# Two-layer block with experts: five gathers ahead of the scatters, a different grouping of expert outputs into planes, and a tail summed on TensorE

**Profile.** The page is one execution under the profiler, slowest core; times in us unless marked ns, Lnnn a source line. Parts: engine busy times, 40 slices in busy tenths (PEclk is TensorE's granted clock), DMA queues, the critical chain, the costliest instruction groups (busy, mean ns, idle before and its releaser), DMA issues.

```text
span 382.2 us, 6496 instructions
## 1 busy us (share of the span) xinstructions
PE 311.8 (82%) x1843; PEld 220.5 (58%) x1843; DVE 266.2 (70%) x832; ACT 167.6 (44%) x417; POOL 242.5 (63%) x297
## 2 busy tenths in 40 slices
PE   3997999997588998789999998989689669852930
PEld 1885878886434555667777666656356436551410
DVE  4853577675877777747676698887758629779393
ACT  1661677675257995144444443423424224100074
POOL 3426478777424552477787787877878777763185
PEclk9996999999569999699999999999999969985995
DMA  8980123332239999645455494949669485977516
GB/s 242 320 361 21 57 71 112 110 110 83 97 38 343 403 402 406 240 118 143 134 150 130 142 318 137 332 108 305 165 199 289 92 260 182 402 244 244 193 40 180
DMA packets 48622, 75.69 MB, mean 198 GB/s; under 512 B 12816, under 2 KB 32272, under 8 KB 48592
## 3 DMA queue, kind: packets, MB, share of 16 engines
q1 hardware_dynamic: 41440, 65.55, 49.7%
q0 software_dynamic: 6784, 8.92, 10.7%
q10 hardware_dynamic: 368, 0.86, 0.7%
HBM read 41.50 MB, written 29.62 MB: 186 GB/s over the span
## 4 chain that ended last, share of the span: by engine, by line
PE 39%; POOL 26%; issue 17%; DVE 9%; DMA 5%; ACT 2%; POOLq 1%; ACTq 0%; DVEq 0%
POOL ffn_plane L660 9%; POOL xg L640 8%; PE bank L989 6%; PE bank L879 4%; PE bank L904 3%; PE bank L907 3%; PE bank L965 3%; PE bank L966 3%; PE bank L967 3%; PE bank L1035 2%; DMA xg<-token_table,idx 2%; PE bank L745 2%; POOL xr L582 2%; DMA ffn_plane<-eo,place 2%; POOL xr L587 2%
## 5 line engine op out<-in xcount | busy, mean ns | idle before, releaser
L660 POOL DMA_INDIRECT ffn_plane<-eo,place x64 | 80.7, 1261 | 23.1 <-issue 18.0
L640 POOL DMA_INDIRECT xg<-token_table,idx x64 | 65.7, 1027 | 23.7 <-issue 18.0
L1196 ACT ACTIVATE gelu<-bank 128x512 f32<-128x512 f32 x64 | 38.2, 597 | 86.2 <-PE bank L967 80.7
L989 PE MATMUL bank<-w_down,hid 128*128 128x128 f32 x512 | 61.8, 280 | 9.4 <-issue 9.4
L989 PEld LDWEIGHTS bank<-w_down,hid 128*128 128x128 f32 x512 | 60.8, 196 | 13.6 <-issue 12.2
L1602 DVE TENSOR_TENSOR hid<-gelu,bank 128x512 f32<-128x512 f32 x64 | 43.6, 683 | 16.8 <-PE bank L967 16.8
L965 PE MATMUL bank<-xgT_hi,w_gu_hi 128*128 128x512 f16 x128 | 49.2, 385 | 1.6 <-DVE xgT_lo L1576 1.6
L966 PE MATMUL bank<-xgT_lo,w_gu_hi 128*128 128x512 f16 x128 | 49.1, 383 | 0.0
L967 PE MATMUL bank<-xgT_hi,w_gu_lo 128*128 128x512 f16 x128 | 49.0, 383 | 0.0
L1222 ACT ACTIVATE xn<-bank,fin_less,fin_rstd 128x128 f32<-128x128 f32 x32 | 11.7, 464 | 32.9 <-POOL fin_less L685 32.9
L1553 DVE TENSOR_TENSOR xn<-xn,xT 128x512 f32<-128x512 f32 x40 | 24.9, 686 | 0.0
(11 more groups left out here) (255 smaller groups left out, 697.7 us busy)
## 6 DMA issues: line engine op xcount, KB each, us to landing
ffn_plane<-hid SPq DMA_DIRECT2D x20, 1024.0 KB, 14.0
xT<-ffn_plane SPq DMA_DIRECT2D x20, 512.0 KB, 6.5
early<-ffn_plane SPq DMA_DIRECT2D x18, 512.0 KB, 6.6
w_gu<-in_w_experts SPq DMA_DIRECT2D x16, 512.0 KB, 7.8
w_down<-in_w_experts SPq DMA_DIRECT2D x16, 256.0 KB, 3.2
x_sb<-in_x SPq DMA_DIRECT2D x8, 256.0 KB, 5.2
xT_now<-xT SPq DMA_DIRECT2D x16, 128.0 KB, 2.0
token_table<-xr SPq DMA_DIRECT2D x16, 128.0 KB, 1.9
```

The source lines that it names most:

```text
L640: nc.gpsimd.indirect_dma_start(out=xg[:, k, t, :], out_offset=None, in_=table[:, :], in_offset=bass.IndirectOffsetOnAxis(ap=idx[:, n, t:t ...
L660: nc.gpsimd.indirect_dma_start(out=planes[plane_of(n)][:, :], out_offset=bass.IndirectOffsetOnAxis(ap=place[:, n, t:t + 1], axis=0), in_=e ...
L989: last = nc.tensor.matmul(made, hid[:, k, c, t * P:(t + 1) * P], w_down[:, k, c * P:(c + 1) * P], start=c == 0, stop=c == IC - 1)
L1196: nc.scalar.activation(gelu[:, c % 2, :], bank[2 + c % 2][:, :], ACT.Gelu, scale=1.0 / W_UP).then_inc(gelu_done, 1)
```

**Old kernel.**

| what | value |
|---|---|
| time, median of 3 executions | 385.25 us (379.67 to 385.56) |
| time of the profiled execution | 383.92 us |
| its span | 382.2 us |
| mean granted TensorE clock | 0.918 of full |
| PE busy | 311.8 us (82%) |
| DVE busy | 266.2 us (70%) |
| POOL busy | 242.5 us (63%) |
| chain that ended last | PE 39%, POOL 26%, issue 17%, DVE 9%, DMA 5% |
| scatters, POOL line 660, x64 | 80.7 us busy, mean 1261 ns |
| gathers, POOL line 640, x64 | 65.7 us busy, mean 1027 ns |

**Computes.**

```python
x = x + layernorm(attention(layernorm(x)))
# the second layer, on flat_x = layernorm(x), 4096 x 128:
scores = softmax(flat_x @ gate_w.T).T
topk_weight, topk_idx = top_k(scores, 512)          # 16 experts x 512 tokens
xg = flat_x[topk_idx]                               # gather
h  = gelu(einsum('ecd,eid->eci', xg, Wg)) * einsum('ecd,eid->eci', xg, Wu)
eo = einsum('eci,edi->ecd', h, Wd) * topk_weight[..., None]
flat_out = zeros_like(flat_x).at[topk_idx.reshape(-1)].add(eo.reshape(-1, d))   # scatter-add
x = x + layernorm(flat_out + shared_expert(flat_x))
```

**Patch.** There are five gather buffers instead of four, and POOL issues the gather of expert n+5 before the scatter of expert n. Experts 6 and 7 get a plane each; experts 10 and 11 share one. Planes are loaded and added one step later in the loop over experts. At the end, VectorE adds the planes of experts 11 and 12 in halves (`add_tail`), the plane of expert 14 is not added on VectorE but loaded to buffers that are free by then and summed by TensorE in PSUM, and the last plane (13 and 15) gets a buffer of its own. In the step of the last expert VectorE does the last `hidden` before plane adds instead of after.

```diff
-    XB, OB, AHEAD = 4, 4, 4
+    XB, OB, AHEAD, LOOKED = 5, 4, 5, 5
-    SHARES = ((0, 1), (2, 3), (4, 5), (6, 7), (8, 9), (10,), (11,), (12,), (14,), (13, 15))
+    SHARES = ((0, 1), (2, 3), (4, 5), (6,), (7,), (8, 9), (10, 11), (12,), (14,), (13, 15))
+    LAG = 5
...
+        LATE = NPL - 2
...
                 for seg in range(4):
+                    t = slice(8 * seg, 8 * seg + 8)
+                    if m == LATE:
+                        sp.dma_start(late_place[seg], planes_v[m][:, t, :]).then_inc(late_loaded[seg], 16)
+                        continue
...
-                    if e == closing(m) + 6:
+                    if e == closing(m) + LAG + 2:
                         load_plane(m)
...
+            load_plane(LATE)
             sp.wait_ge(scattered[(E - 1) % OB], 16 * NS * (E // OB))
             for i, (lo, hi) in enumerate(LAST_LOADS):
-                sp.wait_ge(plane_added, 4 * (NPL - 3) + (hi + 7) // 8)
-                sp.dma_start(arrived[(NPL - 1) % 2][:, lo:hi, :], ...).then_inc(sum_loaded[i], 16)
+                sp.dma_start(last_place[:, lo:hi, :], ...).then_inc(sum_loaded[i], 16)
...
-            for b in range(8):
-                sum_before(b)
-            for i, (lo, hi) in enumerate(LAST_LOADS):
-                pe.wait_ge(sum_loaded[i], 16)
-                for b in range(lo // 4, hi // 4):
-                    nc.tensor.matmul(bank[b][:, :], ident[:, :], arrived[...][:, 4 * b:4 * b + 4, :],
-                                     start=False, stop=True).then_inc(summed, 1)
+            for b in range(4):
+                sum_late(b)
+            for b in range(4):
+                sum_running(b)
+            sum_last(0)
+            for b in range(4, 8):
+                sum_late(b)
+                sum_running(b)
+                sum_last(b - 3)
+            for b in range(5, 8):
+                sum_last(b)
...
-            for m in range(NPL - 1):
+            for m in range(LATE - 2):
                 for seg in range(4):
-                    ADDS.setdefault(closing(m) + 4 + (seg + 2) // 4, []).append((m, seg))
+                    ADDS.setdefault(closing(m) + LAG + (seg + 2) // 4, []).append((m, seg))
...
+                if n == E - 1:
+                    hidden(n, 3)
                 for m, seg in adds:
                     if seg >= 2:
                         add_plane(m, seg)
-                if n < E:
+                if n < E - 1:
                     hidden(n, 3)
...
+            for half in range(2):
+                for m in (LATE - 2, LATE - 1):
+                    for seg in (2 * half, 2 * half + 1):
+                        add_tail(m, seg, 4 * half + seg % 2 + 1)
```

More of the change, by code:

```diff
@@ L327, in build @@
         plane_added = sem("plane_added")
+        late_loaded = [sem(f"late_loaded{seg}") for seg in range(4)]
+        tail_added = sem("tail_added")
         place_step = sem("place_step")
@@ L385, in build @@
         zeros = hid[:, 0, 0:2, :].rearrange("p c n -> p (c n)")
+        LATE = NPL - 2
+        xg_flat = xg[:, :, :, :].rearrange("p k t r -> p (k t r)")
+        late_place = [a.rearrange("p (t d) -> p t d", d=D)
+                      for a in (w_gu[:, 0, :], w_gu[:, 1, :], xg_flat[:, 0:8 * D], xg_flat[:, 8 * D:16 * D])]
+        last_place = hid[:, :, :, :].rearrange("p k c n -> p (k c n)").rearrange("p (t d) -> p t d", d=D)
         LAST = ((0, 4), (4, 12), (12, 20), (20, 28), (28, 32))
@@ L468, in load_plane @@
                 for seg in range(4):
+                    t = slice(8 * seg, 8 * seg + 8)
+                    if m == LATE:
+                        sp.dma_start(late_place[seg], planes_v[m][:, t, :]).then_inc(late_loaded[seg], 16)
+                        continue
                     if m >= 2:
                         sp.wait_ge(plane_added, 4 * (m - 2) + seg + 1)
-                    t = slice(8 * seg, 8 * seg + 8)
                     sp.dma_start(arrived[k][:, t, :], planes_v[m][:, t, :]).then_inc(plane_loaded[k][seg], 16)
@@ L481, in _ @@
                     sp.dma_start(w_down[:, (e - 1) % 2, :], w_experts[e - 1, :, GU:]).then_inc(down_loaded[(e - 1) % 2], 16)
-                for m in range(NPL - 1):
-                    if e == closing(m) + 6:
+                for m in range(LATE):
+                    if e == closing(m) + LAG + 2:
                         load_plane(m)
-            for m in range(NPL - 1):
-                if closing(m) + 6 > E:
+            for m in range(LATE):
+                if closing(m) + LAG + 2 > E:
                     load_plane(m)
+            sp.wait_ge(gu_hi_ready, E)
+            sp.wait_ge(gu_lo_ready, E)
+            sp.wait_ge(xg_turned, E)
+            sp.wait_ge(kept, E)
+            load_plane(LATE)
             sp.wait_ge(scattered[(E - 1) % OB], 16 * NS * (E // OB))
             for i, (lo, hi) in enumerate(LAST_LOADS):
-                sp.wait_ge(plane_added, 4 * (NPL - 3) + (hi + 7) // 8)
-                sp.dma_start(arrived[(NPL - 1) % 2][:, lo:hi, :], planes_v[NPL - 1][:, lo:hi, :]).then_inc(sum_loaded[i], 16)
+                sp.dma_start(last_place[:, lo:hi, :], planes_v[NPL - 1][:, lo:hi, :]).then_inc(sum_loaded[i], 16)
             for g in range(NG):
@@ L1024, in _ @@
                     gate_up(n, 2)
-                if n + AHEAD + 1 < E:
-                    look_up(n + AHEAD + 1)
+                if n + LOOKED < E:
+                    look_up(n + LOOKED)
                 if n < E:
@@ L1031, in _, with sum_late, sum_running, sum_last @@
             pe.wait_ge(tail_scaled, NS)
-            def sum_before(b):
+            def sum_late(b):
                 if b % 2 == 0:
-                    pe.wait_ge(plane_added, 4 * (NPL - 2) + b // 2 + 1)
-                nc.tensor.matmul(bank[b][:, :], ident[:, :], hsum[:, 4 * b:4 * b + 4, :], start=True, stop=False)
-            for b in range(8):
-                sum_before(b)
-            for i, (lo, hi) in enumerate(LAST_LOADS):
-                pe.wait_ge(sum_loaded[i], 16)
-                for b in range(lo // 4, hi // 4):
-                    nc.tensor.matmul(bank[b][:, :], ident[:, :], arrived[(NPL - 1) % 2][:, 4 * b:4 * b + 4, :],
-                                     start=False, stop=True).then_inc(summed, 1)
+                    pe.wait_ge(late_loaded[b // 2], 16)
+                nc.tensor.matmul(bank[b][:, :], ident[:, :], late_place[b // 2][:, b % 2 * 4:b % 2 * 4 + 4, :],
+                                 start=True, stop=False)
+            def sum_running(b):
+                if b % 2 == 0:
+                    pe.wait_ge(tail_added, (3, 4, 7, 8)[b // 2])
+                nc.tensor.matmul(bank[b][:, :], ident[:, :], hsum[:, 4 * b:4 * b + 4, :], start=False, stop=False)
+            def sum_last(b):
+                for i, (lo, hi) in enumerate(LAST_LOADS):
+                    if lo == 4 * b:
+                        pe.wait_ge(sum_loaded[i], 16)
+                nc.tensor.matmul(bank[b][:, :], ident[:, :], last_place[:, 4 * b:4 * b + 4, :],
+                                 start=False, stop=True).then_inc(summed, 1)
+            for b in range(4):
[9 more added lines that the diff above has]
+                sum_last(b)
         @block.scalar
@@ L1606, in _ @@
                 start_slots(n)
-            for n in range(AHEAD + 1):
+            for n in range(LOOKED):
                 index(n)
-                if n + 2 < AHEAD + 1:
+                if n + 2 < LOOKED:
                     start_slots(n + 2)
@@ L1621, in _ @@
             for n in range(E + 1):
-                later = n + AHEAD + 1
+                later = n + LOOKED
                 adds = ADDS.get(n, ())
@@ L1650, in _, with add_tail @@
                         add_plane(m, seg)
-            for n in range(E + 1, E + 5):
-                for m, seg in ADDS.get(n, ()):
-                    add_plane(m, seg)
+            def add_tail(m, seg, after):
+                dve.wait_ge(plane_loaded[m % 2][seg], 16 * (m // 2 + 1))
+                if m == LATE - 2:
+                    dve.wait_ge(plane_added, 4 * (m - 1) + seg + 1)
+                else:
+                    dve.wait_ge(tail_added, after)
+                for t in (slice(8 * seg, 8 * seg + 4), slice(8 * seg + 4, 8 * seg + 8)):
+                    last = nc.vector.tensor_tensor(hsum[:, t, :], hsum[:, t, :], arrived[m % 2][:, t, :], ALU.add)
+                last.then_inc(tail_added, 1)
+            for half in range(2):
+                for m in (LATE - 2, LATE - 1):
+                    for seg in (2 * half, 2 * half + 1):
+                        add_tail(m, seg, 4 * half + seg % 2 + 1)
             def last_stats(n):
```

**Outcome.** The edit cost 1.9% of the run time.

The kernel with the change takes 390.14 us (389.0 to 391.14) against 384.94 us: ratio 1.0193, 95% interval 1.0148 to 1.0238. A second comparison on another chip gave 390.16 against 383.33 us, 1.018 (1.0116 to 1.0244). It is slower by 5 to 7 us, just over the top of the range (389.5).

The account below looks back on a forecast made before the run. POOL was taken as the bound from first gather to last scatter. Three waits gone (3.6 us) against expert 11's 5 us; in the tail 3 us gained, 2.5 us lost; sum about 1 us less: 384.0 us, range 378.0 to 389.5.

Parts of the forecast that it names:

- POOL's three waits go: On POOL, scatters of experts 7, 14 and 15 stop waiting 1.06, 0.83 and 2.65 us: 3.6 us less.
- the adding scatters stay six: On POOL, adding scatters take longer (1.61 or 1.69 against 0.96 us), but six experts add before and after.
- The last gather came 6.2 us earlier, not 8: On POOL, the last gather comes some 8 us earlier, so TensorE's part ends earlier.
- the bound up to the last scatter: POOL bounds the kernel from first gather to last scatter, its gathers and scatters following each other at 0.3 us.
- expert 11's wait: On POOL, expert 11 adds to 10's plane with no gather between them: about 5 us idle.
- The last scatter was to end at 348.5 us: On POOL, the last scatter ends near 348.5 us instead of 347.2.
- With that work done before, the last plane can be summed from about 356 us: 3 us gained.: In the tail, the running sum no longer keeps TensorE busy until 359.26 us, so the last plane starts 3 us sooner.
- the later banks are ready some 2.5 us later relative to the first: In the tail, eight further products, as many as took 7.03 us, come between the banks: some 2.5 us later.
- two terms of the tail: In the tail, 3 us gained by summing the last plane earlier, and later banks ready some 2.5 us later.
- the counter-case: Expert 11's wait reaches the long end, TensorE's clock is low at the last plane: 5 us later, 390 us; slower 0.08.

Follow-up runs that it names:

- the tail alone: The changed kernel with four gather buffers, four gathers ahead, the old shares and the old lag, only the new tail staying: 384.42 us, ratio 1.0016.

**Why the prediction was wrong.**

The prediction said 384.0 us, no change to speak of; the kernel with the change takes 390.14 us against 384.94.

**The main cause** is two costs that add up, and a small gain. Five gathers ahead alone gave 381.7 us against 383.33. The new shares, in which expert 11 adds to expert 10's plane, cost 5.2 us on top (386.93 against 381.7 us with the old tail) and 4.1 us with the new one (390.16 against 386.02). The new tail, in which TensorE instead of VectorE sums expert 14's plane, costs 3.2 us (390.16 against 386.93) to 4.3 us (386.02 against 381.7). So -1.6 + 5.2 + 3.2 makes the 6.8 us between 383.33 and 390.16 (the times of before on the two chips, 383.25 and 383.33 us, agree). The intervals are 0.4 to 0.6% wide to either side, some 2 us, so which of the two costs is larger is not settled. The 4.1 and the 4.3 us rest on the 386.02 us of the change with the old shares, in whose profile a scatter was held for 4.88 us by something unknown; the 5.2 and the 3.2 us do not.

**How they work.** With the scatter of expert 11 right behind that of expert 10, POOL stands idle 5.87 us until expert 10's rows have landed. All later scatters move back by it, expert 14's plane among them. The new tail has TensorE wait for just that plane before it does anything else: it is idle for 23.35 us, then runs 24 products one after the other, 349.64 to 373.3 us. That chain has nearly the same length from its first product to the end wherever it starts: 38.5 us with the whole change, 38.0 us with the tail alone, 38.0 us with the old shares, against 31.5 us for the 16 products of before. With the eight products of the running sum put first, and nothing else changed, the kernel took 384.22 us: the order took 5.9 us that the change need not have paid, although expert 11 still waited 6.01 us. The right order together with the old shares was not run.

**Right, but worth nothing at the end: POOL's three waits go, and the adding scatters stay six.** The waits of 1.06, 0.83 and 2.65 us are gone. The last gather came 6.2 us earlier, not 8, and TensorE's expert work ended earlier: the last expert's down products start at 322.48 us instead of 336.31. The prediction called POOL the bound up to the last scatter. It was not: before, the chain that ended last left POOL with a gather that started at 303.11 us and ran on through the last experts on TensorE and the plane adds on VectorE (start, length, what):

```profile
303.11 5.79 DMA xg<-token_table,idx
...
336.31 5.45 PE bank L989 x32
342.65 0.74 DVE xn L1553 x2
...
349.88 0.69 DVE xn L1553
350.70 8.72 PE bank L1035 x16
```

With the change the last experts are done early, and the chain stays with POOL until expert 14's last scatter, at 341.04 us.

**Right in kind, too small: expert 11's wait.** POOL was to stand idle for about 5 us, from landings of 4 to 6.7 us, of which the 4 us count from the end of a scatter's issue and the 6.7 us from its start. It measured 5.87 us, 5.6 us above the usual 0.3 us. The last scatter was to end at 348.5 us and ended at 350.89. Of the 2.4 us that are missing, 0.9 us is a later first gather (159.28 against 158.41 us), 0.6 us the longer wait, 0.4 us a wait of expert 9's scatter (0.74 us), and 0.5 us longer issues (scatters 82.4 against 80.7 us in all, gathers 64.5 against 65.7).

**The step that failed: "With that work done before, the last plane can be summed from about 356 us: 3 us gained."** The work was not done before. The step counted the products and left out their order: TensorE ran them in the order of the program, the first of them waited for expert 14's plane until 349.64 us, and the running sum's products, whose first half VectorE had added by 343.4 us, stood behind it. The first product of the last plane began at 359.39 us, as before (359.26), so none of the 3 us came. Not all of it was the order's: the last plane's load was issued only at 355.11 us, because the scatters ended later. With the running sum's products first, at 344.04 us, as the step had assumed, the last plane's first product came 2.9 us after the issue of its load; by that, an estimate, it could have begun at 358.0 us here.

**Mis-sized: "the later banks are ready some 2.5 us later relative to the first".** From the first product of the last plane to the end of the span it took 22.9 us before (359.26 to 382.2) and 28.7 us after (359.39 to 388.1): 5.8 us. Eight products of 0.86 us between the banks are 6.9 us, and the norm that follows hides only about 1 us of them, not the 4.5 us that the prediction took. With the running sum's products first, and so none between the banks, it took 23.7 us. The prediction's two terms of the tail, 3 us less and 2.5 us more, make 0.5 us less, not the 1 us that it wrote; measured they are 0.1 us more and 5.8 us more, together the 5.9 us between the two spans.

**Right for part of the way: the counter-case.** It named 390 us, by a long wait of expert 11 and a low clock when the last plane arrives; that the time is 390.14 us is in part luck. The wait came. The clock was low earlier, for the first four products (6.48 us, against 3.60 us for four at full clock), and had risen when the last plane's products began. Before, the same ramp had cost 1.7 us (8.72 us for eight products, against 7.03), so by these rows it cost some 1.2 us more after the change. A chain that ends on a queue's order was not among the cases at all.

**Not in the prediction: why the new tail costs nothing with four gathers ahead.** With four gathers ahead and the old shares the new tail took 384.42 us, against 383.25 us no difference that can be told. In the kernel before VectorE's plane adds hold TensorE's products back until 350.70 us; with the new tail TensorE waits only for expert 14's plane and starts at 344.31 us, 6.4 us sooner, which pays for a chain that is 6.5 us longer. With five gathers ahead and the new shares VectorE has time to spare and itself waits for expert 14's plane: TensorE starts at 350.73 us with the old tail and at 349.64 us with the new one, 1.1 us sooner, for a chain that is 5.1 us longer (38.5 against 33.4 us). So the tail's cost comes out.

**What to carry to other kernels.**

Work that is moved to an idle engine is free only if the engine can start it when its inputs are there: read the order of its queue, and put the work whose inputs come first in front of the wait for the last one. When two scatters add to one tensor, put other work of the same queue between them; with four gathers between, experts 6 and 7 lost 1.06 us, and without them experts 10 and 11 lost 5.87 us. Two changes that are neutral or good alone can cost together: relieving an engine pays only while that engine ends the chain, and with five gathers ahead VectorE no longer did.

**What the runs showed of the hardware.**

- A group of four scatters was not complete until 6.02 us after its last issue began (expert 10), 5.06 us after the issue's end, while one plain scatter keeps POOL busy for 0.96 us. The page "Perfetto Trace Analysis" of the Trainium skill, section "DMA Instruction — SWDGE (GPSIMD)", says that the profile's end of such an instruction is the end of descriptor generation and not of the data's movement; this trace agrees by that 5.06 us.
- An adding scatter keeps POOL busy for 1.55 to 2.1 us where a plain one mostly takes 0.96 us, before and after.
- Now and then an issue is held on POOL with no wait shown: a plain scatter for 4.88 us with the old shares put back (331.36 us), another for 3.26 us with the running sum's products first, a gather for 3.28 us with five gathers ahead alone. What held them is open.
